# Two weighted sums back to back behind two steps of scores, and the transpose of the maxima one step earlier

### What does this kernel compute?

```python
def attention(x, qkv_w, qkv_b, out_w, out_b):        # x is layer-normed
    q, k, v = split(x @ qkv_w + qkv_b); q, k = rotary(q), rotary(k)
    weights = softmax(q @ k.T * 8 ** -0.5)             # per head, 512 x 512
    return (weights @ v) @ out_w + out_b
x = x + attention(layernorm(x), a); x = x + ffn(layernorm(x))   # ffn: silu, dequantized weights
x = x + attention(layernorm(x), b); x = x + ffn(layernorm(x))
```

### What does the change do?

Within a step the list had `exp`, `max`, and the `pv` of the step before. Now the `pv` of an even step waits for that of the odd step behind it: TensorE's order goes from exp, max, pv, exp, max, pv to exp, max, exp, max, pv, pv. The copy of a group's sums stays where it was. The transpose of a group's maxima comes one step earlier in the list.

```diff
-MAX_T, O_T = 4.6, 2.85
+MAX_T, O_T = 3.6, 2.85
 PV_T = 1.75
...
     for m in range(STEPS):
         at(max_step(m) + 0.3, "max", m)
         at(exp_step(m), "exp", m)
-        at(exp_step(m) + PV_T, "pv", m)
+        at(exp_step(m | 1) + PV_T, "pv", m)
```

### What did one profiled run look like?

One profiled execution on the slowest core, in us unless ns is written; L12 is line 12 of the kernel. 1 busy time (PEld: TensorE's weight loads), 2 busy tenths in 40 slices (PEclk: granted clock), 3 DMA queues, 4 the chain that ended last, 5 costly groups with the idle time before them and its releaser, 6 DMA issues.

```text
span 322.7 us, 6848 instructions; the slowest of 8 cores (312.7 to 322.7 us)
## 1 busy us (share of the span) xinstructions
PE 281.6 (87%) x2405; PEld 125.6 (39%) x2405; DVE 231.7 (72%) x507; ACT 195.3 (61%) x419; POOL 130.0 (40%) x265
## 2 busy tenths in 40 slices
PE   5698998999598989899987979989498999999884
PEld 2343333433234334434442533434144434533454
DVE  4593989889677877887139888889477998761221
ACT  2211038788378667788940386877377878789431
POOL 6363235382315248337603573552215143243060
PEclk9589999999869999999998979999789999999995
DMA  6955500016700000000690000065400000000000
GB/s 155 190 160 180 147 1 3 3 53 221 217 7 2 3 2 3 3 1 15 217 258 7 1 3 1 3 214 149 133 1 12 9 4 3 20 3 3 0 18 16
DMA packets 22546, 19.72 MB, mean 61 GB/s; under 512 B 2160, under 2 KB 20336, under 8 KB 22512
## 3 DMA queue, kind: packets, MB, share of 16 engines
q1 hardware_dynamic: 21744, 19.02, 20.5%
q10 hardware_dynamic: 768, 0.26, 0.4%
HBM read 10.88 MB, written 8.13 MB: 59 GB/s over the span
## 4 chain that ended last, share of the span: by engine, by line
PE 49%; DVE 19%; ACT 14%; issue 7%; DMA 7%; POOL 1%; ACTq 1%; DVEq 0%; POOLq 0%
DVE neg_max L778 11%; PE o_bank L541 10%; ACT probs L676 9%; PE vec_bank L513 7%; PE act_bank L524 6%; DMA qk_stack<-max_rows 6%; PE vec_bank L660 6%; PE o_bank L553 4%; PE act_bank L652 3%; PE o_bank L567 3%; PE act_bank L620 3%; PE act_bank L497 2%; ACT fc_y L745 2%; PE vec_bank L602 2%; DVE xn L862 2%
## 5 line engine op out<-in xcount | busy, mean ns | idle before, releaser
L778 DVE TENSOR_REDUCE neg_max<-vec_bank 128x1 f32<-128x512 f32 x256 | 160.8, 681 | 27.1 <-PE vec_bank L513 25.3
L676 ACT ACTIVATE probs<-act_bank 128x512 f32<-128x512 f32 x256 | 137.5, 603 | 49.4 <-PE act_bank L524 45.2
L541 PE MATMUL o_bank<-probs,v_sb 128*32 128x256 f32 x1024 | 85.0, 400 | 4.1 <-ACT probs L676 3.7
L513 PE MATMUL vec_bank<-qk_stack 64*128 64x512 bf16 x256 | 64.4, 399 | 5.6 <-DVE neg_max L778 3.0
L524 PE MATMUL act_bank<-qk_stack 64*128 64x256 bf16 x512 | 51.9, 282 | 12.4 <-DMA qk_stack<-max_rows 8.8
L944 POOL CAST max_parts<-neg_max 128x8 bf16<-128x8 f32 x32 | 7.8, 244 | 103.1 <-DVE neg_max L778 103.0
L524 PEld LDWEIGHTS act_bank<-qk_stack 64*128 64x128 bf16 x512 | 15.0, 95 | 58.6 <-ACT probs L676 23.5
L541 PEld LDWEIGHTS o_bank<-probs,v_sb 128*32 128x32 f32 x1024 | 21.5, 109 | 30.9 <-ACT probs L676 13.4
L513 PEld LDWEIGHTS vec_bank<-qk_stack 64*128 64x128 bf16 x256 | 19.2, 97 | 25.5 <-DVE neg_max L778 15.2
L840 DVE SCALAR_TENSOR_TENSOR act_sb<-fc_t,fc_y 128x512 f32<-128x512 f32 x16 | 11.9, 741 | 17.9 <-ACT fc_t L749 17.9
L660 PE MATMUL vec_bank<-w,act_sb 128*128 128x128 f32 x128 | 18.3, 301 | 5.9 <-DVE act_sb L840 5.9
(11 more groups left out here) (85 smaller groups left out, 312.9 us busy)
## 6 DMA issues: line engine op xcount, KB each, us to landing
qk_stack<-qk_dram SPq DMA_DIRECT2D x7, 512.0 KB, 6.6
qk_dram<-parts SPq DMA_DIRECT2D x8, 384.0 KB, 3.1
qk_dram<-parts SPq DMA_DIRECT2D x4, 768.0 KB, 3.9
qk_stack<-qk_dram SPq DMA_DIRECT2D x11, 256.0 KB, 4.4
qk_dram<-parts SPq DMA_DIRECT2D x8, 128.0 KB, 4.1
qk_stack<-qk_dram SPq DMA_DIRECT2D x7, 128.0 KB, 4.2
x_all<-in_x SPq DMA_DIRECT2D x2, 256.0 KB, 4.4
w_sb<-in_w_attn SPq DMA_DIRECT2D x2, 256.0 KB, 4.5
```

The lines of the kernel that those rows point to most:

```text
L513: nc.tensor.matmul(vec_slot(("max", m, s))[:, :], q_stack[item % 2][rows, 2 * g + a, qt * P:(qt + 1) * P], k_stack[item % 2][rows, 2 * g + ...
L541: mm = nc.tensor.matmul(o_bank[32 * j:32 * j + 32, 0:HT], v_sb[item % 2][:, kc, 4 * g + j, :], probs[:, e % PBUF, s, a, :], start=kc == 0, ...
L676: nc.scalar.activation(probs[:, u % PBUF, s].rearrange("p a n -> p (a n)"), act_bank[n % ACT_RING][:, :], ACT.Exp, scale=SCALE).then_inc(a ...
L778: nc.vector.tensor_reduce(neg_max[:, n % 2, qt, s:s + 1, a], vec_bank[place % VEC_RING][:, :], AX_X, ALU.max, negate=True).then_inc(vec_re ...
```

### How long did it take before?

| | before |
|---|---|
| median of three runs | 323.42 us |
| profiled execution: its own time | 324.56 us |
| profiled execution: span of the slowest core | 322.7 us |
| TensorE busy | 281.6 us (87%) |
| VectorE busy | 231.7 us (72%) |
| ScalarE busy | 195.3 us (61%) |
| chain that ended last, TensorE / VectorE / ScalarE | 49% / 19% / 14% |
| same chain, DMA of the rows of maxima | 6% |

### Did it help?

The edit cost 1.2% of the run time.

The changed kernel takes 325.43 us (median of 11 runs, 322.95 to 328.56) against 323.42 us before (11 runs beside them): a ratio of 1.0122, 95% interval 1.0076 to 1.0169. It is slower by about 1%. The ratio leaves out runs in the chip's slower state (the profile of the last experiment was taken in such a run), so it is not the quotient of the two medians. In the profiled executions the mean span of the eight cores went from 315.5 to 320.0 us. So differences of mean spans between single profiled executions are good to about 2 us.

A forecast was written before the change was run, and what follows sets the result against it. VectorE was taken to pace clean attention steps, TensorE those with projections, feed-forward matmuls and transposes between. Gains of 4 + 3 + 1 less 2 gave 6 us: 317.5 us, between 310 and 325.

The forecast's parts named there:

- 0.16 us for each pair at the borders between scores and sums: TensorE, attention steps: 0.08 us entering a sum and as much leaving it; over 64 pairs 10 us of TensorE's time.
- 40% of that reaches the end: Of TensorE's 10 us saved at the borders, 4 us count, since VectorE paces the rest.
- 2 us for the lumpier feed of VectorE: A cost of 2 us set against the gains, for scores reaching VectorE less evenly.
- its way to the slower side: Three banks, two sums and other work: VectorE dry 0.1 us a pair, no gain, about 330 us; slower by over 1%: 0.18.
- 3 us from the earlier DMA of the maxima: Two DMAs on the chain, 6.28 and 7.26 us, start a step of 1.1 to 1.5 us earlier; 3 us together.
- the other transposes, which were to have slack: Transposes of maxima other than the two with DMA on the chain: they have slack and bring nothing.
- 1 us from more time behind the copy of the sums: A sum gets more time behind the copy that frees its bank; perhaps 1 us in all.

The follow-up runs named there:

- the last experiment: Kernel before with maxima of 256 of 512 columns, exponentials scaled by 0.001, maxima's transpose at 3.82 steps, sums in pairs: 310.64 us, ratio 0.9599.

### Why was the prediction wrong?

It forecast 317.5 us, 6 us faster; the kernel became about 1% slower, and 325.43 us lies just above the range of 310 to 325.

The main cause: with two sums in one gap VectorE runs out of scores of which to take maxima. In groups of four steps with little other work between, the pairs alone, with the transpose left where it was, took 6.1 to 6.4 us against 5.7 before (the kernel 327.05 us, ratio 1.0169, 1.0017 to 1.0321). On one core TensorE stopped 30 times instead of 10 because the ring of three banks had none free for the next scores, and on the mean of the eight cores VectorE waited 29.2 us for scores instead of 21.4, 7.8 us more, where the span grew by 6.5. With maxima taken of half the columns, pairs made no difference (5.65 and 6.02 us against 5.58 and 5.99 with single sums); that comparison had the transpose of the maxima at another place, and single sums with whole maxima were not run there.

How it comes about, in one group of the changed kernel: in a pair the scores of two maxima stand 0.43 us apart on TensorE. That is four banks for a ring of three, so TensorE stops until VectorE has read one. The two sums then start late; from the last bank to the next scores of a maximum TensorE has about 2 us to do, with transposes between, and VectorE is dry for 0.66 us. With single sums it waited 0.19 us for scores in that whole group. The Trainium skill, "Perfetto Trace Analysis", section "Optimization Strategy", says that the same gap repeating on the engine that should be saturated can mean too few buffers in SBUF or PSUM; the trace agrees, with gaps of 0.23 and 0.66 us behind the two pairs of that group and its three banks, but no run had a fourth bank.

In the profiled executions the account is this: the two groups whose scores wait for the DMA of the maxima gained 6.1 us, the other 29 intervals between groups lost 10.1, of which 6.8 come with the pairs alone and about 3 more with the early transpose. The balance, 4.0 us longer, fits the ratio of 1.0122, which is 3.9 us; the mean spans of all executions that count say less, 1.5 us (317.8 to 319.3).

Point by point:

- "0.16 us for each pair at the borders between scores and sums": right in a stretch without stops, even low. Two sums took 1.01 instead of 1.14 us, and the scores of a maximum that no sum follows 0.21 instead of 0.31 us, so 0.23 us a pair. For 64 pairs that would be 15 us; TensorE's busy time fell by 5.5 us on the mean core, and by 0.8 with the pairs alone. Where the rest went was not followed. The Trainium skill, "TensorEngine Tiling (Array Packing)", section "Key Properties", says that a change of tiling mode drains TensorE; that fits, since the scores use 64 rows and the sums 32 columns of the array, but no run here separates the mode from the type of the data.
- "40% of that reaches the end", 4 us: this step failed. Nothing is seen of it. In the groups with little other work TensorE was not what ended the step: VectorE's maxima lay back to back before (3.86 us for six; idle for 0.35 us of a group's 5.74), ScalarE was idle for 0.87 us, 0.74 of them at a DMA issue, and with the maxima halved ScalarE held the groups at 5.6 to 6.0 us.
- "2 us for the lumpier feed of VectorE": the term that was mis-sized. With the pairs alone the 29 intervals became 6.8 us longer, where this term and the 4 us of gain together promised 2 us less. The prediction had the mechanism as its way to the slower side, at 0.1 us a pair and none of the gain: 6.4 us, close to the 6.8 measured. What was wrong is the weight that it gave to the two.
- "3 us from the earlier DMA of the maxima": right in kind, low in size. The two groups with that wait went from 10.20 to 7.70 and from 10.30 to 6.66 us, 6.1 us together, and with the early transpose alone to 7.20 and 7.32 us. But the other transposes, which were to have slack and bring nothing, cost something. The copy and the 0.6 us DMA issue now precede the copy of the sums on ScalarE. With single sums that costs TensorE 20.1 us in 24 stops, and the early transpose alone made the kernel slower (328.76 us, ratio 1.0223, 1.0036 to 1.0409).
- "1 us from more time behind the copy of the sums": there was little to gain, since before the change TensorE's sums waited 0.3 us in all for that copy (core 2). The transpose of the sums lost instead: 9.8 us of waits in the changed kernel. They stood mostly beside the path, since taking them away left the groups with little other work at 6.1 to 6.8 us and the mean span at 320.0 and 320.7 us.

The two halves help each other: in the profiled executions the pairs alone lengthened the mean span by 6.5 us, the early transpose alone by 9.0, both by 4.5. The pair gives the copy on ScalarE time (the sums' wait of 20.1 us for it does not show with pairs); the early transpose spares the scores their wait for the DMA. That pairs alone are worse than both is within the spread of other executions.

### What carries over to other kernels?

Before grouping like work on one engine, count what the grouping does to the engine it feeds: the longest gap between two deliveries against the work that the buffers hold. Here three banks of 0.60 us of maxima each did not cover the 2 us of a pair. A saving on an engine counts only where that engine ends the step; find the second limit too before pricing the gain. And a job moved on one engine's list moves on all of them: look at what it now stands ahead of on each.

### What did the runs show of the hardware that was not expected?

A DMA issued from ScalarE's queue held ScalarE for about 0.7 us: the copy of the sums behind it began 0.09 us after the 0.61 us issue had ended (281.18 against 280.48 + 0.61), though its input, the sums, had been finished for about 0.5 us (280.65). The profile puts that idle time down to another engine, the scores on TensorE, which had no part in it.

VectorE's maximum of 256 columns took 417 ns against 681 ns for 512, well over half. Most of that does not count: back to back, the next maximum starts about 82 ns before the one ahead has ended, and from start to start it is 0.34 us against 0.60. An estimate from these two: about 0.08 us of each does not depend on the length (2 x 0.34 - 0.60).
